# Early-fusion block, one core: QKV product from rounded parts and remainders, and the coming image's first fold moved to the end of the step

### What is the reference?

```python
h = concat([einsum('bcij,ce->bije', pooled, channel_weights), txt])      # 64 x 228 x 192
xn = norm_scale * layernorm(h) + norm_bias
qkv = xn @ W_attn + b_attn                  # 192 -> 576, in float32
q, k = rope(q), rope(k)                     # 12 heads of 16
att = softmax([sinks, causal(q @ k.T / 4)])[..., 1:]
h = h + ((att @ v) @ W_proj + b_proj) * rezero
x = layernorm(h)
top_p, top_i = top_k(softmax(x @ gate_w.T), 2)   # 8 experts, capacity 4560
h = h + sum over the two experts of weight * (x' + down(silu(g) * u))
```

### Which lines change?

`xn_t`, the float32 copy of the turned tokens, becomes `xn_hi`, the same copy rounded to fp32r by ScalarE, and `xn_lo`, the remainder, which VectorE subtracts from the PSUM bank in a new function `low_xn`, placed after the first `pool_image` and ahead of the first `rotate`. The weights are split once in the same way, at the end of VectorE's step 0 (`split_qkv`). `make_qk` and `make_v` do three fp32r products for each float32 product and wait for the remainder. On GpSimd the first fold of the coming image goes behind the scatters at the end of the step; the other two keep their order, one between the two norms and one behind the second.

```diff
+        def split_qkv(dve):
+            dve.wait_ge(bias_placed, 16)
+            nc.vector.tensor_copy(qkv_hi[:, :, :], w_qkv).then_inc(qkv_rounded, 1)
+            dve.wait_ge(qkv_rounded, 1)
+            nc.vector.tensor_tensor(qkv_lo[:, :, :], w_qkv, qkv_hi[:, :, :].bitcast(fp32), ALU.subtract).then_inc(qkv_split, 1)
...
+        def low_xn(dve, at):
+            dve.wait_ge(xn_ready, at.b + 1)
+            nc.vector.tensor_tensor(xn_lo[:, :, :], bank[6][0:C1, 0:2 * T].rearrange("p (c n) -> p c n", c=2),
+                                    xn_hi[:, :, :].bitcast(fp32), ALU.subtract).then_inc(xn_split, 1)
...
-            nc.scalar.activation(xn_t[:, :, :], bank[6][0:C1, 0:2 * T].rearrange("p (c n) -> p c n", c=2),
+            nc.scalar.activation(xn_hi[:, :, :], bank[6][0:C1, 0:2 * T].rearrange("p (c n) -> p c n", c=2),
                                  ACT.Copy).then_inc(xn_ready, 1)
...
+        PRODUCTS = [(c, x_part, w_part) for c in range(2)
+                    for x_part, w_part in ((xn_hi, qkv_hi), (xn_hi, qkv_lo), (xn_lo, qkv_hi))]
         def make_qk(pe, at, t):
             n = at.b + 1
-            pe.wait_ge(xn_ready, n)
+            if isinstance(at.b, int) and at.b == 0:
+                pe.wait_ge(qkv_split, 1)
+            pe.wait_ge(xn_split, n)
             if t == 1:
                 pe.wait_ge(qk_read[0], n)
-            for c in range(2):
-                ins = nc.tensor.matmul(bank[6][0:TT, 0:2 * D], xn_t[:, c, TT * t:TT * (t + 1)], w_qkv[:, c, 0:2 * D],
-                                       start=(c == 0), stop=(c == 1))
+            for i, (c, x_part, w_part) in enumerate(PRODUCTS):
+                ins = nc.tensor.matmul(bank[6][0:TT, 0:2 * D], x_part[:, c, TT * t:TT * (t + 1)], w_part[:, c, 0:2 * D],
+                                       start=(i == 0), stop=(i == len(PRODUCTS) - 1))
             ins.then_inc(qk_made[t], 1)
...
(make_v: the same, with the columns 2 * D to 3 * D)
...
             if p:
                 pool_image(dve, p, 0)
             if a:
+                low_xn(dve, a)
                 rotate(dve, a, 0)
...
(pass1_gpsimd)
+                coming = Batch(half, par, -1) if known is None or known + 1 < B else None
                 if a:
                     inverse_std(pool, a, norm1)
+                if known == 0:
+                    fold_image(pool, p, 0)
                 if p:
-                    fold_image(pool, p, 0)
+                    fold_image(pool, p, 1)
                 if z:
                     inverse_std(pool, z, norm2)
                 if p:
-                    fold_image(pool, p, 1)
+                    fold_image(pool, p, 2)
                 if a:
                     add_rotation(pool, a, 0)
-                if p:
-                    fold_image(pool, p, 2)
-                if a:
                     add_rotation(pool, a, 1)
                     low_parts(pool, a, 0)
                     low_parts(pool, a, 1)
...
                 if known is not None and known >= B:
                     scatter_waits(pool, z, fill)
+                if coming:
+                    fold_image(pool, coming, 0)
```

More of the change, by code:

```diff
@@ L173, in build @@
         bias_col = sb("bias_col", [C, 2])
-        w_qkv = sb("w_qkv", [C1, 2, 3 * D])
+        qkv_hi = sb("qkv_hi", [C1, 2, 3 * D], fp32r)
+        qkv_lo = sb("qkv_lo", [C1, 2, 3 * D], fp32r)
         w_out = sb("w_out", [C1, 2, D])
@@ L198, in build @@
         xn = sb("xn", [TT, 2, 2, C1])
-        xn_t = sb("xn_t", [C1, 2, T])
+        xn_hi = sb("xn_hi", [C1, 2, T], fp32r)
+        xn_lo = sb("xn_lo", [C1, 2, T], fp32r)
         rot_c = sb("rot_c", [TT, 2, 2 * D])
@@ L222, in build @@
             start += width
+        w_qkv = prob[0:C1, start:start + 6 * D].rearrange("p (c n) -> p c n", c=2)
+        assert start + 6 * D <= HEADS * T
         prob0 = prob[0:TT + 1, :].rearrange("p (a n) -> p a n", a=HEADS)
@@ L291, in build @@
         bias_placed = sem("bias_placed")
+        qkv_rounded, qkv_split = sem("qkv_rounded"), sem("qkv_split")
         held = sem("held")
@@ L309, in build @@
         xn_turned, xn_ready = sem("xn_turned"), sem("xn_ready")
+        xn_split = sem("xn_split")
         qk_made = [sem(f"qk_made{t}") for t in range(2)]
@@ L492, in setup_tensor @@
             last.then_inc(fold_done, 1)
-            pe.wait_ge(prepared, 1)
-            pe.wait_ge(bias_placed, 16)
+        def split_qkv(dve):
[3 more added lines that the diff above has]
+            nc.vector.tensor_tensor(qkv_lo[:, :, :], w_qkv, qkv_hi[:, :, :].bitcast(fp32), ALU.subtract).then_inc(qkv_split, 1)
         ROUTE = 9
@@ L877, in make_v @@
             for t in range(2):
-                for c in range(2):
-                    ins = nc.tensor.matmul(bank[6][0:TT, D * t:D * (t + 1)], xn_t[:, c, TT * t:TT * (t + 1)],
-                                           w_qkv[:, c, 2 * D:3 * D], start=(c == 0), stop=(c == 1))
+                for i, (c, x_part, w_part) in enumerate(PRODUCTS):
+                    ins = nc.tensor.matmul(bank[6][0:TT, D * t:D * (t + 1)], x_part[:, c, TT * t:TT * (t + 1)],
+                                           w_part[:, c, 2 * D:3 * D], start=(i == 0), stop=(i == len(PRODUCTS) - 1))
             ins.then_inc(v_made, 1)
@@ L1200, in step_vector @@
                 place_k(dve, a, 5)
+            if p and isinstance(p.b, int) and p.b == 0:
+                split_qkv(dve)
         PEEL = 6
@@ L1275, in pass1_gpsimd @@
                 one(half, 1, fill=True)
-            with pool.Fori(FILLS // 2, B // 2) as half:
+            with pool.Fori(FILLS // 2, B // 2 - 1) as half:
                 one(half, 0, fill=False)
                 one(half, 1, fill=False)
-            for i in range(B, B + 4):
+            for i in range(B - 2, B + 4):
                 one(i // 2, i % 2, i)
```

### Where does the old version spend its time?

The page is one execution under the profiler, slowest core; times in us unless marked ns, Lnnn a source line. Parts: engine busy times, 40 slices in busy tenths (PEclk is TensorE's granted clock), DMA queues, the critical chain, the costliest instruction groups (busy, mean ns, idle before and its releaser), DMA issues. The chain is left out here.

```text
span 2889.0 us, 65152 instructions
## 1 busy us (share of the span) xinstructions
PE 2744.3 (95%) x21264; PEld 2448.1 (85%) x21264; DVE 2070.2 (72%) x5725; ACT 1699.0 (59%) x4074; POOL 2017.9 (70%) x2070
## 2 busy tenths in 40 slices
PE   3899999999999999999999949999999999999998
PEld 2788888888888888888888839999998899999997
DVE  3577777777777777777777736767676667676766
ACT  1466666666666666666666635656565556555655
POOL 3678888888888888888888724556565656665655
PEclk8899999999999999999999969999999999999999
DMA  6355555444444444444444123233434233324242
GB/s 198 134 173 182 186 179 176 132 114 122 124 124 124 124 120 116 112 116 115 124 124 124 29 52 66 43 67 49 67 51 66 45 66 53 69 45 66 43 70 43
DMA packets 206030, 291.15 MB, mean 101 GB/s; under 512 B 96164, under 2 KB 167941, under 8 KB 205898
## 3 DMA queue, kind: packets, MB, share of 16 engines
q1 hardware_dynamic: 82666, 240.09, 28.6%
q0 software_dynamic: 122880, 47.00, 11.6%
q10 hardware_dynamic: 352, 2.41, 0.3%
HBM read 200.42 MB, written 93.90 MB: 102 GB/s over the span
## 5 line engine op out<-in xcount | busy, mean ns | idle before, releaser
L1504 POOL DMA_INDIRECT out<-arena,who x320 | 595.1, 1860 | 293.9 <-DVE who L1383 180.5
L693 POOL TENSOR_TENSOR arena<-arena 112x896 f32<-112x896 f32 x192 | 402.5, 2097 | 12.8 <-DMA arena<-in_x 12.8
L1477 PE MATMUL bank<-w_dn,hid 128*114 128x192 f32 x3840 | 401.9, 264 | 0.0
L1477 PEld LDWEIGHTS bank<-w_dn,hid 128*114 128x114 f32 x3840 | 390.3, 180 | 0.0
L575 DVE TENSOR_REDUCE top<-bank 114x2 f32<-114x456 f32 (+1 forms) x576 | 349.8, 622 | 47.4 <-PE bank L938 35.6
L1450 ACT ACTIVATE arena<-bank 128x456 f32<-128x456 f32 x320 | 176.3, 551 | 349.0 <-PE bank L1441 338.6
L1295 POOL DMA_INDIRECT moe_rows<-row,slot x256 | 293.8, 1148 | 103.1 <-issue 84.8
L552 ACT ACTIVATE pieces<-bank 64x456 fp32r<-64x456 f32 x384 | 208.2, 542 | 134.9 <-PE bank L914 132.6
L1454 DVE TENSOR_TENSOR arena<-bank,arena 128x456 f32<-128x456 f32 x320 | 201.5, 630 | 96.7 <-ACT arena L1450 84.0
L1437 PE MATMUL bank<-pieces 128*128 128x456 f32 x640 | 241.7, 378 | 22.6 <-DVE arena L1454 15.1
L733 POOL TENSOR_TENSOR qk<-rot_c,qk 114x384 fp32r<-114x384 f32 x256 | 252.5, 1008 | 10.9 <-ACT qk L754 5.8
(11 more groups left out here) (170 smaller groups left out, 6995.1 us busy)
## 6 DMA issues: line engine op xcount, KB each, us to landing
arena<-in_x SPq DMA_DIRECT2D x63, 2352.0 KB, 12.0
arena<-moe_rows SPq DMA_DIRECT2D x82, 363.4 KB
moe_rows<-filler SPq DMA_DIRECT2D x20, 1453.5 KB
out<-h SPq DMA_DIRECT2D x64, 171.0 KB
out<-arena,who POOLq DMA_INDIRECT x320, 5.0
arena<-in_w_t SPq DMA_DIRECT2D x9, 512.0 KB, 7.0
arena<-in_w_t SPq DMA_DIRECT2D x18, 256.0 KB, 7.7
moe_rows<-row,slot POOLq DMA_INDIRECT x256, 7.2
```

The costliest lines, as they stand in the source:

```text
L693: nc.gpsimd.tensor_tensor(xin[at.par][:, g, 0:mid], xin[at.par][:, g, 0:mid], xin[at.par][:, g, mid:XF], ALU.add).then_inc(x_folded, 1)
L1477: ins = nc.tensor.matmul(dst, hid2[:, j, h_part, at], w_dn2[e_par][:, j, w_part, :], start=(j == 0 and s % 2 == 0 and part == 0), stop=(j ...
L1504: nc.gpsimd.indirect_dma_start(out=out[:, :], out_offset=bass.IndirectOffsetOnAxis(ap=who[par][:, s:s + 1], axis=0), in_=ys[par][:, s, :], ...
```

### What were the times without the change?

| what | value |
|---|---|
| device time, median of 3 | 2897.94 us (2890.73 to 2903.82) |
| the profiled execution | 2890.78 us, span 2889.0 us |
| TensorE clock granted | 0.977 of full speed over the span, 1.00 from 600 to 1600 us |
| 600 to 1100 us (first pass): busy | TensorE 497.31, VectorE 389.11, ScalarE 318.76, GpSimd 418.45 us |
| 1640 to 2889 us (second pass): busy | TensorE 1174.44, VectorE 844.13, ScalarE 709.48, GpSimd 713.13 us |
| a step of the first pass | 24.84 us (GpSimd's first instruction of the first norm at 1206.87 and at 1231.71 us) |

### What was predicted before the run?

TensorE's work and a loop with GpSimd bound the 24.84 us step; the stall eats the products' saving, so 64 steps of 24.8 to 24.9 us stay near 2898. Predicted 2894 us, 8 in 10 between 2862 and 2920.

### Faster or slower?

The kernel now needs 0.87% more time.

The changed kernel took 2916.14 us (median of 7 runs, 2910.08 to 2923.98) beside 2890.73 us for the kernel before on the same chip (7 runs, 2884.86 to 2903.82). The ratio is 1.0087, 95% interval 1.0067 to 1.0107: slower by about 25 us. The time itself lies inside the predicted 2862 to 2920 us, but that range was set beside a kernel before of 2897.94 us, and its upper end is 0.76% above that. Almost no change was forecast; side by side the change cost 0.87%. The profiled executions lie 21.8 us apart (spans 2910.8 and 2889.0 us).

The account below looks back on a forecast made before the run.

Parts of the forecast that it names:

- The stall: First pass: TensorE's product waits for the tokens' remainder, made behind the first pooling; a stall of 0.85 us.
- The saving of the products: TensorE, queries and keys: rounded products save 0.3 to 0.35 us a half, nearly 0.7 us a step.
- The price of the float32 products: TensorE: four records of one half of queries and keys take 1.55 us, about 1.35 without filling the array.
- The price of the rounded ones: TensorE: six fp32r products of 384 columns take about 1.0 us, from 0.21 us for a 456-column matmul.
- The second half ends at about the old time.: TensorE, queries and keys: after the stall the first half ends 0.45 us later, the second at about the old time.
- The values: TensorE's products for the values: almost no saving, as twelve short matmuls are paced by their weight loads.
- GpSimd: 2.1 us of folding fill a 2.08 us wait; second addition waits for VectorE's rotation, remainders end within 0.2 us of before.
- The other side: Later rotations and ScalarE's roundings slip, only 0.4 us won back: step grows 0.45 us, 2927 us; slower by over 0.5%: 0.25.

Follow-up runs that it names:

- kernel without a remainder: Changed kernel without VectorE's remainder of the tokens (it stays zero); TensorE does all six products, waiting for the rounded copy alone: 2880.93 us, ratio 0.9962.
- the spare instruction: Kernel making no remainder, plus a same-size VectorE subtraction in its place into an unread tile, TensorE not waiting for it: 2882.86 us, ratio 0.9990.

### Why was the prediction wrong?

The changed kernel took 2916.14 us beside 2890.73, where almost no change was forecast. The main cause of the slower time is TensorE's new wait for the remainder of the tokens, which VectorE makes only after it has pooled the first part of the next image. The wait costs about 0.8 us in each step of about 25 us, and the cheaper products give back less than 0.5. Two runs show it: with the remainder made ahead of that pooling, and nothing else changed, the mean step fell from 25.263 to 24.668 us and the time to 2890.99 us; with float32 products and the moved fold, the wait alone made the step rise from 24.938 to 25.724 us and the time from 2891.88 to 2935.13 us.

- *The stall.* The prediction put it at 0.85 us, from the pooling's end and the length of a 456-column cast. The product started 0.75 us later after the turning of the tokens than before (2.42 us behind it instead of 1.67). Mechanism and place were right and the size nearly so; the working was loose, as the starts it gave, 1212.4 instead of 1211.51 us, lie 0.89 us apart.
- *The saving of the products: the term that failed.* The prediction expected 0.3 to 0.35 us for each half of the queries and keys, nearly 0.7 us a step. From the start of a product to the start of the rotation that waits for it the time fell from 1.58 to 1.38 us for the first half and from 1.55 to 1.31 for the second: 0.20 and 0.24 us. The price of the float32 products, 1.35 us a half without the filling of the array, held: in the step after, the rotation starts 0.20 us behind the start of the matmul that follows the six products, and with the same 0.20 us taken off for the filling, 1.58 and 1.55 leave 1.38 and 1.35. The price of the rounded ones did not. The prediction put six products of 384 columns at about 1.0 us, though the pace it took them from, 0.21 us for 456 columns, gives 1.06. In the step after, the later ones follow each other at 0.16 to 0.19 us, 0.177 on average, which is that pace; but the first stands 0.28 or 0.24 us ahead of the second, so that six take 1.18 and 1.11 us. The Trainium skill, in "FP8 and Floating Point Precision", section "TensorE Precision Notes", counts four passes for a true float32 product, so three rounded products are three quarters of it. By that, a half of two float32 products at 384 columns and 2.4 GHz would save an estimated 0.32 us (a quarter of 2 x 4 x 384 / 2.4 ns); the traces show 0.20 and 0.24, and they decide.
- *"The second half ends at about the old time."* By the prediction's own terms, a stall of 0.85 less a saving of nearly 0.7, it should have been some 0.15 us late. The stall came out 0.1 us smaller and the saving a quarter of a microsecond smaller, 0.44, so the second rotation began 0.28 us late. The delay did not pass through GpSimd's second addition, which began 0.16 us earlier after the first norm than before. It passed through the fixed order of the engines' work: ScalarE's second rounding began 0.27 us late, the remainders ended 0.28 us late where at most 0.2 was forecast, the turning of queries and keys came 0.27 us late, and the next step too. The mean of 40 steps grew by 0.318 us, from 24.945 to 25.263; over 64 steps that is 20 of the 21.8 us between the profiled spans.
- *The values.* Almost nothing was expected, and the twelve short products take 1.26 us from the first to the instruction behind them, where the eight float32 records took 1.30. That held.
- *GpSimd.* The prediction said that taking a fold out ahead of the remainders brings little, as the second addition then waits for VectorE's rotation. With the folds' order changed alone the time stayed (ratio 1.0006, 0.9984 to 1.0028), and the freed time became waits of 1.59 us for the rotation and 0.53 us for ScalarE's second rounding. The latter was not in the forecast; it is why the remainders could not end early even where the rotation was on time. Together with the late products the new order helps a little, 25.263 us a step against 25.391 with the old one.
- *The other side.* The case named for a slower kernel, a stall of which only part is won back, is what happened. It was priced at 0.45 us a step and came to 0.32. The 0.4 us that it let come back is close to the 0.44 measured, but for another reason: the rounded products saved less, and this size was luck. A 0.75 to 0.8 us stall that stood in the sum for certain, against a saving estimated from another shape, should have had more than one chance in four.

### What carries over to other kernels?

Splitting an operand into a rounded part and a remainder puts one more engine and one more hand-over between the operand and the product, and where an in-order engine has to make the remainder, its place in that engine's queue decides the price. Put it ahead of work that nobody waits for yet; here one exchange was worth 0.6 us a step. All six products had to wait here, though only two of them use the remainder, because the remainder is read out of the PSUM bank (`bank[6]`) into which the first product writes; products into another bank were not tried. Price a group of products from the start of the group to the start of the instruction that waits for it, in the shape that it will have: the pace of one wide matmul inside a long stream gave 1.06 us for six where they took 1.11 and 1.18.

When two engines' loops close at nearly the same length, relief on one of them alone (the moved fold) showed nothing: 24.938 us a step against 24.945.

### What did the runs show of the hardware?

**A shorter step was lost again to the clock.** The kernel without a remainder had steps 0.49 us shorter than the kernel before from 600 us on, yet its profiled execution took 485.41 us for its first 18 steps where the kernel before took 456.11 (from the norm at 126.94 and 127.00 us). In that stretch scattered rows have to land before ScalarE writes new ones, and TensorE waits for ScalarE. ScalarE and TensorE in one such step:

```profile
208.59 0.98 ACT L794 ACTIVATE row<-h,shifted,rstd 114x192 f32<-114x192 f32 x2 [2.87 <-DMA moe_rows<-row,slot]
```

```profile
207.46 0.37 PE L988 MATMUL bank<-shift_t,sel 128*115 128x228 f32 x2
209.63 0.59 PE L1054 MATMUL bank<-ident,row 114*96 114x114 f32 x4 [1.80 <-ACT row L794]
```

And the windows around it (busy us, then granted clock, DMA share, GB/s):

```profile
204.00:208.00 4.00, 3.83 (x38) 3.20 (x37) 2.80 (x5) 1.58 (x4) 3.77 (x6) 1.00 0.39 122
208.00:212.00 4.00, 2.37 (x14) 2.35 (x15) 2.11 (x4) 3.16 (x7) 1.40 (x3) 0.85 0.06 20
212.00:216.00 4.00, 4.00 (x21) 3.82 (x20) 1.70 (x5) 0.60 (x2) 3.05 (x4) 0.50 0.26 82
...
232.00:236.00 4.00, 4.00 (x15) 3.69 (x16) 1.49 (x6) 1.09 (x2) 0.00 (x0) 0.50 0.26 96
236.00:240.00 4.00, 4.00 (x24) 3.80 (x22) 1.50 (x5) 1.65 (x4) 1.11 (x3) 0.73 0.00 0
```

TensorE had stood idle for 1.80 us and gone back to work at 209.63; the granted clock then fell from 1.00 to 0.50 (2.4 to 1.2 GHz), and it stayed there for some 27 us although TensorE was busy throughout; that step took 37.51 us. Two more steps of this execution took 35.04 and 37.89 us; waits of 1.75 and 2.08 us at the same place stood ahead of their stretches at 0.50. The Trainium skill, in "TensorE: Matmul & The Clock Gate", section "HAM oscillation — how this bites in real kernels", tells of a matmul kernel in which the wait for a DMA sends the array back to the half clock each time; this trace agrees that the fall stands behind a wait which goes back to a DMA, but it did not come each time. The kernel before also has waits of up to 1.6 us at the same place and kept a clock of 1.00 from 150 to 600 us. What makes one such wait cost the clock and another not was not tested. Of the eight profiled executions, only the three with shorter steps than before (the remainder ahead of the pooling, no remainder, the spare instruction) fell to 0.50 between 150 and 600 us, with longest waits there of 2.0, 2.1 and 3.0 us. These three kernels' runs, ten each, also scatter over 36 to 40 us (2865.70 to 2901.53 without a remainder) where the ten with the moved fold alone scatter over 15. That fits, but it is not shown to come from the clock: 27 runs of the kernel before scatter over 32 us.

**The first of a run of matmuls is dearer.** Among the six 384-column products the first stands 0.28 us (or 0.24) ahead of the second, and the last ones 0.177 us apart. The Trainium skill, in "TensorE: Matmul & The Clock Gate", section "Back-to-back issue gap", gives N / 2.4 + 2.5 ns for the gap of a matmul taken by itself at the full clock, which makes an estimated 162.5 ns for 384 columns; the trace, with a weight load for each, shows 177 ns (1228.60 to 1229.13 us for three).
